# Two graph-attention layers on one core: order and size of the first loads, and place of twelve matmuls at the end

## The edit

In the opening, x of the first graph comes in four loads (one for each 128 tokens) with a semaphore each, and the statistics of a tile wait for that tile alone. The first adjacency comes in four loads too, issued by SyncE: two ahead of the v weights and two behind them; before, POOL issued it as one load once x had landed. DVE runs the statistics, their aggregation and the first weight's split ahead of its wait for the small constants. In the closing, the four shares of chunk 0 no longer stand behind the last `pv`: two of them stand behind the first two of the four `tp` of the last chunk, two behind the last `pv` part of chunk 1. The four shares of chunk 1 and the four of chunk 2 stay at the end. The twelve products are the same.

```diff
@@ SyncE
+            def load_adj_first(t):
+                sp.dma_start(m.bias[0][:, t], tokens(adj[0])[:, t]).then_inc(adj_first[t], 16)
...
-            sp.dma_start(m.xin[:], tokens(x[0])).then_inc(x_first, 16)
+            for t in range(NT):
+                sp.dma_start(m.xin[:, t], tokens(x[0])[:, t]).then_inc(x_first[t], 16)
             load_weight(0, 0)
             load_weight(0, 1)
             sp.dma_start(m.beta[:], beta.rearrange("(a n) -> a n", a=1).to_broadcast([P, 1])).then_inc(small_in, 16)
             sp.dma_start(m.bq[:], bq).then_inc(small_in, 16)
             sp.dma_start(m.bk[:], bk).then_inc(small_in, 16)
+            load_adj_first(0)
+            load_adj_first(1)
             load_weight(0, 2)
+            load_adj_first(2)
+            load_adj_first(3)
@@ PE
+            def share(i, t):
+                return nc.tensor.matmul(m.sc[:, i, 0:D], m.oT[:, t, P * i:P * (i + 1)], m.wo[:, t, :], start=t == 0, stop=t == DT - 1)
+
+            def first_shares(tiles):
+                pe.wait_ge(scores_done, UNITS * DT * GRAPHS)
+                pe.wait_ge(pv_done, DT * (GRAPHS - 1) + 1)
+                for n in tiles:
+                    share(n, 0)
+
+            def second_shares():
+                pe.wait_ge(pv_done, DT * (GRAPHS - 1) + 2)
+                for n in range(NT):
+                    share(n, 1)
+
             def last_post(i):
-
-                def share(i, t):
-                    return nc.tensor.matmul(m.sc[:, i, 0:D], m.oT[:, t, P * i:P * (i + 1)], m.wo[:, t, :], start=t == 0, stop=t == DT - 1)
                 if i == 0:
-                    pe.wait_ge(pv_done, DT * GRAPHS - 1)
-                    pe.wait_ge(scores_done, UNITS * DT * GRAPHS)
-                    for n in range(NT):
-                        for t in range(DT - 1):
-                            share(n, t)
                     pe.wait_ge(pv_done, DT * GRAPHS)
                 share(i, DT - 1).then_inc(ready["post"], 1)
...
                 for x in in_step(g, c, t):
                     item(*x)
+                    if x[0] == "tp" and DT * g + c == LAST and x[2] % HC < 2:
+                        first_shares((x[2] % HC,))
             for x in CLOSING:
+                if x == ("post", GRAPHS - 1, 0):
+                    second_shares()
                 item(*x)
+                if x == ("pv", GRAPHS - 1, PARTS * (DT - 1) - 1):
+                    first_shares((2, 3))
@@ DVE
                 for t in tiles:
+                    if g == 0:
+                        dve.wait_ge(x_first[t], LOADS)
                     nc.vector.bn_stats(m.stats[:, t, :], m.xin[:, t, :]).then_inc(stats_done, 1)
...
+            stats(0, range(NT))
+            aggregate(0)
+            split_low(0, 0)
             dve.wait_ge(small_in, 48)
             nc.vector.tensor_scalar(m.nbeta[:], m.beta[:], -1.0, None, ALU.mult).then_inc(small_done, 1)
             nc.vector.tensor_scalar(m.bqs[:], m.bq[:], -scale[0], None, ALU.mult).then_inc(small_done, 1)
-            stats(0, range(NT))
-            aggregate(0)
-            split_low(0, 0)
             split_low(0, 1)
@@ POOL
-                if i == 0:
-                    pool.wait_ge(adj_loaded[0], LOADS * (g + 1))
+                if g == 0:
+                    pool.wait_ge(adj_first[i], LOADS)
+                elif i == 0:
+                    pool.wait_ge(adj_loaded[0], LOADS * g)
...
-            pool.wait_ge(x_first, LOADS)
-            load_adj(0)
             pool.wait_ge(const_set, m.consts)
             rstd(0)
```

More of the change, by code:

```diff
@@ L153, in two_layers @@
         weights_high, weights_split = [sem(f"high_{n}") for n in "qkv"], [sem(f"split_{n}") for n in "qkv"]
-        x_first, x_loaded, res_loaded, x_stored = sem("x_first"), sem("x_loaded"), sem("res_loaded"), sem("x_stored")
+        x_first, adj_first, x_loaded, res_loaded, x_stored = [sem(f"x_first_{t}") for t in range(NT)], [sem(f"adj_first_{t}") for t in range(NT)], sem("x_loaded"), sem("res_loaded"), sem("x_stored")
         adj_loaded = [sem("adj_loaded_0"), sem("adj_loaded_1")]
@@ L461, in stats @@
             def stats(g, tiles):
[L462 to L466, removed]
+                if g and tiles[0] == 0:
+                    dve.wait_ge(x_loaded, LOADS * g)
                 for t in tiles:
+                    if g == 0:
+                        dve.wait_ge(x_first[t], LOADS)
                     nc.vector.bn_stats(m.stats[:, t, :], m.xin[:, t, :]).then_inc(stats_done, 1)
```

## The program it belongs to

```python
h = relu(layernorm(x))
# layer 0: q, k, v have biases; the mask is the adjacency
s = q @ k.T / sqrt(32) + beta * adj
s = where(adj > 0, s, -9e15)
x = x + softmax(s) @ v
h = relu(layernorm(x))
# layer 1: the adjacency counts twice as a bias, rows that are all zero give zero
s = q @ k.T / sqrt(384) + 2 * adj
x = x + (nan_to_num(softmax(where(any(s != 0), s, -inf))) @ v) @ Wo.T + bo
```

## Where the time went without the edit

| what | value |
|---|---|
| median of 3 runs | 1971.93 us |
| profiled execution, its own time | 1970.11 us |
| profiled execution, span | 1968.1 us |
| PE busy | 1892.9 us (96%) |
| DVE busy | 1823.9 us (93%) |
| ACT busy | 1609.7 us (82%) |
| POOL busy | 995.1 us (51%) |
| chain that ended last | PE 63%, DVE 30%, issue 3%, ACT 1%, DMA 1%, POOL 1% |
| granted TensorE clock, mean | 0.996 |

### Its profile

The page is one execution under the profiler, slowest core; times in us unless marked ns, Lnnn a source line. Parts: engine busy times, 40 slices in busy tenths (PEclk is TensorE's granted clock), DMA queues, the critical chain, the costliest instruction groups (busy, mean ns, idle before and its releaser), DMA issues.

```text
span 1968.1 us, 50014 instructions
## 1 busy us (share of the span) xinstructions
PE 1892.9 (96%) x18336; PEld 1226.6 (62%) x18336; DVE 1823.9 (93%) x3989; ACT 1609.7 (82%) x4151; POOL 995.1 (51%) x1238
## 2 busy tenths in 40 slices
PE   5999999999999999997999999999999999999998
PEld 3566666666666666665666666666666666666665
DVE  5999999999999999998899999999999999999994
ACT  5898988998989889987887777877787777877785
POOL 6466655556766555564353444344343444344331
PEclk9999999999999999999999999999999999999999
DMA  4888989999899999898787887887787887787774
GB/s 138 198 220 227 226 229 231 238 230 241 225 230 225 231 232 236 230 236 213 206 230 187 222 202 202 206 212 198 201 210 190 220 201 206 202 213 197 202 196 119
DMA packets 104722, 415.91 MB, mean 211 GB/s; under 512 B 27008, under 2 KB 31104, under 8 KB 104480
## 3 DMA queue, kind: packets, MB, share of 16 engines
q1 hardware_dynamic: 77728, 305.24, 64.4%
q0 software_dynamic: 26752, 107.49, 17.2%
HBM read 88.61 MB, written 25.17 MB: 58 GB/s over the span
## 4 chain that ended last, share of the span: by engine, by line
PE 63%; DVE 30%; issue 3%; ACT 1%; DMA 1%; POOL 1%; SPq 0%; DVEq 0%; POOLq 0%
DVE s L408 16%; PE ring L294 15%; PE sc L259 15%; PE out L355 11%; DVE pt L421 11%; PE ring L276 6%; PE ring L323 6%; PE ring L302 5%; PE ring L285 2%; PE ring L325 1%; PE ring L314 1%; DVE stats L468 1%; ACT s L531 1%; DVE nmax L408 1%; DMA bias<-in_adj 1%
## 5 line engine op out<-in xcount | busy, mean ns | idle before, releaser
L531 ACT ACTIVATE s<-s,nmax 128x512 f32<-128x512 f32 x1536 | 1095.9, 727 | 200.2 <-DVE nmax L408 199.5
L408 DVE CUSTOM_DVE_ANT_0 s<-sc,bias 128x512 f32<-128x512 f32 x1536 | 968.0, 686 | 55.3 <-PE sc L259 34.7
L421 DVE STREAM_TRANSPOSE pt<-s 128x2048 f32<-128x2048 f32 x285 | 656.8, 2305 | 0.0
L259 PE MATMUL sc<-k,q 32*128 32x512 f32 x3072 | 439.8, 642 | 49.6 <-DVE nmax L408 42.5
L531 ACT ACTIVATION_READ_ACCUMULATOR s<-s,nmax 128x1 f32 x1536 | 313.3, 204 | 0.0
L355 PE MATMUL out<-pk,v 128*32 128x192 f32 x6080 | 286.5, 329 | 0.0
L355 PEld LDWEIGHTS out<-pk,v 128*32 128x32 f32 x6080 | 178.0, 109 | 135.6 <-issue 98.3
L703 POOL TENSOR_TENSOR v<-v,bvx 128x384 f32<-128x384 f32 x64 | 64.6, 1010 | 369.9 <-ACT v L593 369.9
L302 PE MATMUL ring<-wv,hT 128*128 128x384 f32 x1152 | 247.7, 352 | 0.0
L294 PE MATMUL ring<-hT,wq 128*128 128x512 f32 x864 | 241.9, 412 | 1.7 <-DVE hT L436 1.7
L294 PE MATMUL ring<-hT,wk 128*128 128x512 f32 x864 | 239.8, 416 | 0.0
(11 more groups left out here) (94 smaller groups left out, 1897.8 us busy)
## 6 DMA issues: line engine op xcount, KB each, us to landing
pk<-pt SPq DMA_DIRECT2D x1520, 192.0 KB, 4.6
bias<-in_adj POOLq DMA_DIRECT2D x32, 1024.0 KB, 9.6
res<-in_x POOLq DMA_DIRECT2D x16, 768.0 KB, 4.9
x_between<-res POOLq DMA_DIRECT2D x16, 768.0 KB, 5.4
xin<-x_between POOLq DMA_DIRECT2D x16, 768.0 KB, 6.9
res<-x_between POOLq DMA_DIRECT2D x16, 768.0 KB, 5.3
xin<-in_x POOLq DMA_DIRECT2D x15, 768.0 KB, 8.3
out_x<-res POOLq DMA_DIRECT2D x15, 768.0 KB, 3.8
```

Source lines behind the costliest of these rows:

```text
L259: mm = nc.tensor.matmul(m.sc[:, j, :], m.q[rows, s % 2, P * t:P * (t + 1)], m.k[rows, s % 2, :], start=True, stop=True)
L408: nc.vector.tensor_tensor_reduce(out=m.s[:, t % 2, j, :], in0=m.sc[:, j, :], in1=m.bias[g % 2][:, t, :], scale=s_scale[layer], scalar=3.0e ...
L421: nc.vector.transpose(out=to, in_=m.s[:, t % 2].rearrange("p j (i a e) -> p (j i) a e", a=QUADS, e=HD)).then_inc(turned, 1)
L531: nc.scalar.activation(tile, tile, ACT.Exp, bias=m.nmax[s % 2][:, t, j:j + 1], scale=-1.0, accum_out=m.sums[s % 2][:, t, j:j + 1]).then_in ...
```

## Measured

About level: a run takes 0.37% less time than it did.

| | before | after the change |
|---|---|---|
| median of 6 runs | 1972.26 us (1971.09 to 1973.79) | 1964.78 us (1963.86 to 1967.04) |
| ratio, 95% interval | | 0.9963 [0.9951, 0.9976] |
| profiled execution, its own time / span | 1970.11 / 1968.1 us | 1964.66 / 1962.9 us |

The medians are 7.5 us apart, the two profiled executions 5.5, their spans 5.2. Apart from the shorter span the page hardly differs: the busy times are those of before to 1 us, PE even 0.8 us more.

What follows compares the result with a forecast made beforehand. The order of dependent work was taken to bound the two ends, TensorE and VectorE the 1,900 us between. Opening 5.3 plus closing 2.1 gave 7.4 us, so 1971.9 becomes 1964.5 us, range 1961.8 to 1968.3.

Steps and rivals of the forecast that it cites:

- The statistics start with x's landing, and POOL starts on the deviation near 6.9 us instead of 12.48.: Opening: three of four statistics run while x lands, last tile at about 5.8 us, POOL's start 5.6 us earlier.
- The q weights come just in time, and the adjacency is not what the first scores wait for.: Opening: q weights about 1.4 us later, rounded just in time; the mask, begun at 16.27, is wanted only for first scores.
- The feared way to a slower kernel: Adjacency ahead of v weights: opening gives nothing, middle loses some two microseconds, about 1972.5 us; slower by over 0.2%: chance 0.03.
- The opening gives 5.3 us at the first scores.: Opening: the chain of deviation, normalising, transposes, q and k leads straight to the first scores; gain counted as 5.3 us.
- The middle only moves.: Between the two ends: 1,900 us bound by TensorE and VectorE should merely start and end earlier.
- The closing gives 2.1 us: 2.64 leave the end, about 0.55 is paid where they now stand.: Closing: four shares leave the end, 2.64 us; about 0.1 paid among the `tp`, 0.45 at the `oT` wait; gain 2.1.
- The sum of 7.4 us: Whole kernel: 5.3 us from the opening plus 2.1 from the closing, so 1971.9 becomes 1964.5 us.

## Review

### Why the prediction was right in its time, and where one step missed

The main cause of the faster kernel is the order on VectorE: its statistics of x no longer wait until about 9.8 us for small constants that they don't use, while x lies ready from about 5.3 on. With that order alone the kernel took 1966.77 us against 1972.13 (ratio 0.9977, interval 0.9968 to 0.9987), where the whole change had 0.9963; its first scores came 4.4 us earlier. The second cause is the closing: 23.94 us from the last scores to the last residual addition before, 21.9 in every profile with the new places of the products.

- *The statistics start with x's landing, and POOL starts on the deviation near 6.9 us instead of 12.48.* Right in kind, and 0.45 us off: it started at 7.35, as the last tile was there at 6.22 and not at 5.8, and at 7.00 and 7.70 in two more profiles of this opening. The tile-wise loads let three of four statistics run before the last tile landed; in one load with the new order POOL started at 8.01. But four loads delay what is queued behind them, and no net gain of theirs can be measured: the opening with them took 1967.04 us, with the order alone 1966.77, and the loads with the old order made the kernel slower (1974.08 against 1972.13, ratio 1.0012, interval 1.0003 to 1.0022), as the constants then landed at 10.8 instead of 9.8.
- *The q weights come just in time, and the adjacency is not what the first scores wait for.* Right: ScalarE began to round the q weights at 7.74 us instead of 6.93, 0.8 later where 1.4 was forecast, and was done before it could normalise x. With the new order alone the adjacency's mask started at 15.79 us, almost as before (16.27), and the first scores were still 4.4 us earlier. The feared way to a slower kernel, the adjacency holding back weights and mask, did not come: after the change the mask started at 12.33 us and ScalarE began on the v weights at 16.35 instead of 21.32.
- *The opening gives 5.3 us at the first scores.* This step missed in the pair of profiles: the transposes of x began 5.0 us earlier, the first scores only 3.7 (25.34 instead of 29.00). I had carried over the 2.33 us of the q products; they took 3.82, at TensorE's lower clock level. It is a term that was left out, not the mechanism: the products fell on the low level with the old opening too (4.18 us in the profile with the closing alone, where the first scores started at 31.48). At equal level the start of the transposes carries over, to within 0.9 us: 11.0 us from there to the first scores before, 10.8 with the order alone and 11.4 with the loads alone, all with products of 2.33 us; 12.3 to 12.8 us with the changed opening in three profiles and 13.2 with the old one, all with products of 3.82 or 4.18. Among these four, the first scores came at 24.3 to 25.3 us instead of 31.48. In plain times the opening alone gave 5.1 us by the medians (1967.04 against 1972.13) and 4.1 by the ratio of 0.9979, somewhat less than the 5.3.
- *The middle only moves.* Right: 1912.9 us before, 1913.1 after. Other profiles gave 1910.0 and 1910.2, where the granted clock between 900 and 1000 us was 0.97 instead of 0.93. That is scatter of single executions: these two were the fastest of the ten runs of their kernels, by 3.4 and 3.9 us under the medians.
- *The closing gives 2.1 us: 2.64 leave the end, about 0.55 is paid where they now stand.* Right: 2.04 us between the two profiles, and 2.05 with the closing alone. The products at the end took 5.33 us instead of 7.91. The two products among the last transposes filled gaps of TensorE, and the work behind them came 0.03 us later; the two behind the `pv` of the second chunk filled a wait for `oT` and overran it, by 0.54 us. In plain times the closing alone could not be told from nothing (ratio 0.9999, interval 0.9989 to 1.0008), so its size rests on the traces.

The sum of 7.4 us agreed with the 7.5 of the medians better than its parts deserve. The two first profiles put 3.7 + 2.0 together; their middle was 0.2 us longer after the change and the stores behind the last addition took 0.3 more, which makes the 5.2 between their spans. A second set of runs gave 6.1 (1970.99 against 1964.93). Three things that vary between executions of one kernel are large enough to fill the gap: q products fast or slow (about 1.5 us), falls of the clock near 900 to 1000 us (3 us), and POOL's four small operations between the statistics and the normalising, which took 1.9 us in one profile of the changed kernel and 3.0 in the other. Which of them filled it is not shown, so the agreement of the sum to 0.1 us is luck. How often the q products are slow with either opening stays open: with the changed opening they were slow in all three profiles, with the old one in one of two, and in the kernels with half of the opening in none of two. Too few profiles to say that the change makes it likelier.

### What to carry to other kernels

When an engine follows one fixed order, look at what its first wait is for: a constant that lands last, needed by nothing behind it on the critical chain, can hold the whole opening; here moving that one wait was worth about 5 us and splitting the loads nothing that could be measured. Matmuls that only need early results belong in the waits ahead of the final dependency, and the price to expect is their length beyond those waits, not their full length: of 2.6 us moved here, 0.6 was paid. When the chain view names a cause, check in the kernel that the engine waits for that very piece of work. For a change of a few microseconds cut both traces into stages: the closing agreed to 0.05 us from run to run here, while whole times scattered by 3 or more.

### What the runs showed of the hardware that was not expected

- TensorE began at its lower level in every profile without extra work ahead: twelve transposes of x took 2.79 us, and 1.53 when 64 extra transposes stood ahead. The granted clock as printed shows 1.00 there all the same, and 1.00 between 18 and 20 us after the change, where the products took 427 ns each; the durations tell the level. The Trainium skill, page "TensorE: Matmul & The Clock Gate", part on the HAM clock gate, says that an idle array runs at 1.2 GHz until activity releases it, and that the moment differs between runs of one kernel. The traces agree: with the same opening the first q products took 2.33 and 4.18 us.
- Work put ahead of the real work raised the level (1.53 us) but did not hold it over the next wait: TensorE worked at the full level, stood still for 2.76 us and began again, and then the granted clock was 0.62 between 17 and 18 us and 0.50 between 18 and 20, and nine products took 3.50 us.
- A fall of the clock can cost next to nothing. Seven of the eight profiles had a granted clock of 0.91 between 45 and 65 us, and the one with 64 extra transposes had 1.00; with the same 0.91 between 900 and 1000 us its middle took 1913.6 us, and that of the changed kernel without them 1913.7.
- With 192 KB a piece, the first tile of x was there for the statistics at 3.25 us and the last at 6.22, later than the 5.3 of one load of 768 KB. In three more profiles with four loads ahead of the statistics the last tile came by 5.9, at 6.54 and at 6.57: the first tile is early, and the last no earlier.
